# A graph network on one core: the sum of gathered rows and edge features on TensorE instead of VectorE

## The diff under test

Rows and features are multiplied by the identity matrix into one PSUM bank per slot of the ring (banks 4 to 7), the second product accumulating on the first. ScalarE's Relu reads that bank and writes `rows`. VectorE's addition and its waits for the gathers and the features are gone from `edge_sum`; TensorE has these waits instead.

```diff
@@ -587,6 +587,16 @@
+        def add_features(pe, i, r):
+
+            pe.wait_ge(gathered[r], i * (16 * CHUNKS) + 16 * CHUNKS)
+            pe.wait_ge(features_loaded[r], i * 16 + 16)
+            pe.wait_ge(multiplied, i * RING + (r + 1))
+            sums = banks[4 + r][:, 0:CHUNKS * D]
+            pe.matmul(sums, ident[:, :], rows[:, r, :, :].rearrange("p j d -> p (j d)"), start=True, stop=False)
+            pe.matmul(sums, ident[:, :], features[:, r, :, :].rearrange("p j d -> p (j d)"),
+                      start=False, stop=True).then_inc(summed, 1)
+
         def multiply(pe, i, r, features_too=False, two_banks=False):
@@ -635,7 +645,8 @@
                         def message(i, r):
                             if with_features:
                                 act.wait_ge(summed, i * RING + (r + 1))
-                                act.activation(rows[:, r, :, :], rows[:, r, :, :], ACT.Relu)\
+                                act.activation(rows[:, r, :, :], banks[4 + r][:, 0:CHUNKS * D]
+                                               .rearrange("p (j d) -> p j d", d=D), ACT.Relu)\
                                     .then_inc(messages_ready, 1)
@@ -652,6 +663,8 @@
                         pe.sem_inc(multiplied, RING)
                         with pe.Fori(0, ROUNDS) as i:
                             for r in range(RING):
+                                if with_features:
+                                    add_features(pe, i, r)
                                 multiply(pe, i, r, with_features)
@@ -661,11 +674,6 @@
                             for r in range(RING + SELECTS - 1):
                                 if r < RING:
                                     select_destinations(dve, i, r, not with_features)
-                                if r < RING and with_features:
-                                    dve.wait_ge(gathered[r], i * (16 * CHUNKS) + 16 * CHUNKS)
-                                    dve.wait_ge(features_loaded[r], i * 16 + 16)
-                                    dve.tensor_tensor(rows[:, r, :, :], rows[:, r, :, :], features[:, r, :, :],
-                                                      ALU.add).then_inc(summed, 1)
                                 if r >= SELECTS - 1:
                                     add_window(dve, i, r - (SELECTS - 1), 0)
```

## What the kernel has to compute

```python
edge_index = jnp.stack([src, dst])
h = jnp.maximum(_layernorm(x, axis=-1), 0.0)
x = x + _L0_gnn_ref(h, L0_gnn_w, L0_gnn_b, src, dst, edge_weight)
...
h = jnp.maximum(_layernorm(x, axis=-1), 0.0)
x = x + _L3_gnn_ref(h, edge_attr_48, src, dst, L3_gnn_eps)

def _L3_gnn_ref(node_feat, edge_feat, src, dst, eps):
    m = jax.nn.relu(node_feat[src] + edge_feat)
    neigh = jax.ops.segment_sum(m, dst, num_segments=N_NODES)
    return (1.0 + eps[0]) * node_feat + neigh
```

## Baseline

| | |
|---|---|
| median of 3 runs | 11928.48 us (11927.64 to 11931.17) |
| the profiled execution | 11930.12 us, span 11928.3 us |
| TensorE's granted clock, mean | 0.802 of full speed |
| busy: PE, PEld | 8100.5 us (68%), 6460.8 us (54%) |
| busy: DVE, ACT, POOL | 4309.3 us (36%), 2219.8 us (19%), 7860.5 us (66%) |
| the gathers (L573), POOL | 7968 in 7652.8 us, 960 ns each |
| the addition of features (L667), DVE | 404 in 228.3 us, 565 ns each |

### Its profile

How to read it: one execution, slowest core, us unless ns; L and a number is a source line. 1 busy time by engine, 2 the same in 40 slices (tenths; PEclk the granted TensorE clock), 3 DMA queues, 4 the chain that set the end, 5 groups by cost and what they waited for, 6 DMA issues and landing times. The chain is left out here.

```text
span 11928.3 us, 232309 instructions
## 1 busy us (share of the span) xinstructions
PE 8100.5 (68%) x82262; PEld 6460.8 (54%) x82262; DVE 4309.3 (36%) x18178; ACT 2219.8 (19%) x5620; POOL 7860.5 (66%) x8150
## 2 busy tenths in 40 slices
PE   5999999999899998999989999811111111111112
PEld 4999999999666665666666666511111111111111
DVE  7777777777422222222222222222222222222222
ACT  3555555555100000000000000000000000000000
POOL 3444444444477776777777777677777777777776
PEclk8999999999899998999999999855555555555555
DMA  2444444444599997999989999711111111111111
GB/s 99 155 156 156 155 156 154 150 153 155 187 296 297 297 295 232 296 297 295 296 253 296 296 296 296 217 38 38 38 38 38 38 38 38 38 38 38 39 39 39
DMA packets 1141811, 1929.36 MB, mean 162 GB/s; under 512 B 164004, under 2 KB 1119859, under 8 KB 1121068
## 3 DMA queue, kind: packets, MB, share of 16 engines
q1 hardware_dynamic: 880501, 1717.33, 42.7%
q0 software_dynamic: 259872, 200.52, 8.3%
q10 hardware_dynamic: 790, 2.55, 0.1%
HBM read 1500.59 MB, written 419.16 MB: 161 GB/s over the span
## 5 line engine op out<-in xcount | busy, mean ns | idle before, releaser
L573 POOL DMA_INDIRECT rows<-h_rows,src_idx x7968 | 7652.8, 960 | 3175.0 <-issue 2387.6
L736 PE MATMUL bank<-arena,h_sb 128*48 128x224 f32 x21168 | 4081.9, 353 | 87.7 <-DMA arena<-dense 87.7
L600 PE MATMUL bank<-select,rows 128*48 128x64 f32 x15936 | 1407.4, 258 | 3463.3 <-DVE acc L613 2374.8
L736 PEld LDWEIGHTS bank<-arena,h_sb 128*48 128x48 f32 x21168 | 2577.7, 123 | 1435.5 <-DMA arena<-dense 88.2
L600 PEld LDWEIGHTS bank<-select,rows 128*48 128x48 f32 x15936 | 1302.4, 155 | 3598.5 <-issue 3520.5
L1005 ACT ACTIVATE arena<-bank 128x392 f32<-128x392 f32 x2016 | 1636.0, 931 | 1208.7 <-PE bank L991 1204.6
L584 DVE TENSOR_SCALAR select<-iota_now,dst_w 128x64 f32<-128x64 f32 x7968 | 1727.4, 313 | 120.4 <-issue 79.4
L1015 PE MATMUL bank<-arena,h_sb 128*48 128x56 f32 x28224 | 1592.2, 216 | 0.5 <-DVE acc L1027 0.4
L1015 PEld LDWEIGHTS bank<-arena,h_sb 128*48 128x48 f32 x28224 | 1475.4, 125 | 87.6 <-issue 6.4
L976 DVE TENSOR_SCALAR arena<-iota,arena 128x128 f32<-128x128 f32 x4032 | 1422.6, 354 | 116.4 <-issue 110.8
L613 DVE TENSOR_TENSOR acc<-acc,bank 48x64 f32 x996 | 212.7, 214 | 3304.5 <-PE bank L600 2915.5
(11 more groups left out here) (113 smaller groups left out, 760.7 us busy)
## 6 DMA issues: line engine op xcount, KB each, us to landing
arena<-dense SPq DMA_DIRECT2D x1512, 784.0 KB
dense<-arena SPq DMA_DIRECT2D x144, 2744.0 KB
rows<-h_rows,src_idx POOLq DMA_INDIRECT x7968
arena<-edge_attr SPq DMA_DIRECT2D x402, 192.0 KB, 2.4
h_rows<-h_sb SPq DMA_DIRECT2D x10, 1176.0 KB
x_sb<-x ACTq DMA_DIRECT2D x1, 2058.0 KB
out<-x_sb SPq DMA_DIRECT2D x2, 1029.0 KB
arena<-dst SPq DMA_DIRECT2D x3, 512.0 KB
```

Source lines behind the costliest of these rows:

```text
L573: pool.indirect_dma_start(rows[:, r, j, :], None, h_dram[:, :], bass.IndirectOffsetOnAxis(ap=src_idx[:, r, j:j + 1], axis=0),).then_inc(ga ...
L600: last = pe.matmul(bank[0:D, 0:WINDOW], rows[:, r, j, :], select[:, r % SELECTS, j, :], start=(j == 0), stop=(j == CHUNKS - 1))
L736: last = pe.matmul(banks[4][0:D, 0:WIDE], h_sb[:, b * LOW + l, :], piece[:, l, :, :], start=(b == 0 and l == 0), stop=(b == PIECES - 1 and ...
```

## Timing with the edit

New time over old: 0.9918, so faster.

| | before | after |
|---|---|---|
| median | 11928.06 us (11924.47 to 11931.17, 4 runs) | 11826.58 us (11824.43 to 11835.06, 4 runs) |
| profiled execution: time, span | 11930.12, 11928.3 us | 11835.06, 11833.3 us |
| PE busy | 8100.5 us (68%) | 9192.3 us (78%) |
| DVE busy | 4309.3 us (36%) | 4052.4 us (34%) |
| POOL busy | 7860.5 us (66%) | 7766.5 us (66%) |

The ratio of after to before is 0.9918, 95% interval 0.9906 to 0.9931: 101.5 us less by the medians, where 98 were forecast.

A forecast was written before the change was run, and what follows sets the result against it. GpSimd's gathers were taken to bound the last edge pass: 11928.5 us, less 100 for gathers no longer held up, plus 2 for the last slot, gives 11830 us. Expected range: 11812 to 11865 us in 8 cases of 10.

The forecast's parts named there:

- GpSimd's issue of gathers bounds the pass: Last edge pass: GpSimd issues 3,232 indirect gathers one after the other, 0.30 us between them; nothing else sets the pace.
- the addition and its two reads of SBUF were the cause: Last edge pass: VectorE's 0.56 us addition, reading two SBUF operands, keeps a gather out, which then takes 1.30 us.
- The rival, that the landing of the rows made the gather long: Last edge pass: landing rows, not the addition, lengthen the gather; time stays at 11931 us; within 0.2% had chance 0.10.
- the step that one gather in each slot is long: Last edge pass: once per slot, in 404 slots, the gather beginning 0.08 us after the addition takes 1.30 us.
- The sum: Gathers of the last edge pass go back to about 947 ns: 3,232 x 0.031 = 100 us less.
- TensorE's products are hidden: Each slot but the last: two identity products take 2.9 us, the chain 5.8 us of a period of about 10 us.
- The price at the end: Last slot of the pass: the products' 2.9 us stand in for the addition's 0.56 us, 2.3 us more.
- The other way out, a chain of 11 us on TensorE: Last edge pass: TensorE, waiting for ScalarE, sets the pace instead of GpSimd; 12190 us; slower by over 0.2% had 0.04.

## Looking back

### Why the prediction was right, and where a step was off

The main cause of the measured outcome: in the kernel before, VectorE's addition of 128x384 fp32 elements with both operands in SBUF began, when a slot's rows had landed, 0.05 to 0.23 us ahead of one of GpSimd's gathers, and held that gather up until it was done. 314 gathers of 3,232 lasted 1.15 to 1.33 us instead of 0.95, 100 us together, and GpSimd's gathers set the pace of the last pass. After the change no gather is above 1.1 us, and the gathers of the pass take 98.0 us less.

- That GpSimd's issue of gathers bounds the pass was right. Its gathers follow each other 0.30 us apart before and after, their mean falls from 978 to 948 ns, and doubling TensorE's identity products leaves the gathers of the pass at 4042 us, against 4048 with them once.
- That the addition and its two reads of SBUF were the cause was read from the order of starts in the trace, and the runs show it. An idle addition of two SBUF operands, put back on VectorE with the sum left on TensorE, brings back 235 long gathers and 84 us in the pass (11923.4 us). The old addition with one operand brought into PSUM, as long and as early, has no long gather (11831.2 us). The rival, that the landing of the rows made the gather long, falls: with that operand in PSUM the addition, released by the same landing, began more than 0.045 us ahead of a gather in 104 slots, and with the sum on TensorE its first product did so in 134, and none of these gathers is long.
- Off was the step that one gather in each slot is long. It is 314 slots of 404 in that trace, and 218 in another execution of the same kernel that took 28 us less. Where the gather begins first, or at most 0.045 us behind the addition, it keeps its 0.95 us (90 slots of the first trace). The sum didn't suffer, since it was taken from the mean of all gathers (31 ns times 3,232) and not from 0.35 us times 404, which would have given 141 us. The size of the gain is that of the runs timed with the change, and it is luck that the trace behind the forecast was of the same kind: with 218 long gathers the kernel before has only 74.5 us to win back. The change itself was not timed beside those later runs, so its gain there isn't known; two other ways of taking the collision away (one operand in PSUM, and the addition behind the selection) took 64.7 and 71.7 us off the kernel before that was timed beside them, by the medians.
- That TensorE's products are hidden was right: 2.9 us for two, 5.5 us for the slot's chain where 5.8 were worked out, of a period of 10.02 us.
- The price at the end was mis-sized: 2.3 us for one last slot were forecast, 5.1 us were measured. The last two slots are padded, and both wait for the features that are loaded last, so two chains run bare, one after the other: the second sum starts 5.4 us after the first where it was 2.6, and from there to the last window it is 5.5 us where it was 4.0. (The last scatter product takes 1.06 us and not 1.91, as the granted clock has risen from 0.50 to 1.00 by then; else it would be more.) With no sum at all the stretch behind the last gather is 6.1 us shorter than with the products.
- The other way out, a chain of 11 us on TensorE, did not come: even with both products twice the kernel took 11835.4 us. Its price was also worked out too low: 11 us are 1.0 us over the period of 10.0 that the gathers set after the change, and 404 times that on 11830 us is about 12230 us and not 12190.

The gain owes nothing to TensorE. With the same addition on VectorE, only behind the building of a slot's one-hot matrices once its rows have landed, the kernel took 11830.5 us, where the kernel before took 11902.2 us beside it.

### What to carry to other kernels

Where GpSimd sets the pace, look in its timeline for single instructions that are longer than their neighbours, and at what another engine began just ahead of them: the mean hides that the loss sits in one gather of ten. Then try first to change the order of starts: here that added no work, and the stretch behind the last gather stayed at 38.9 us. Reading one of the two operands from PSUM (42.5 us there) and moving the work to another engine (43.9 us) took the long gathers away as well, and their price shows where the pipeline drains. Work out such a gain from the mean over the whole pass, not from the worst case times the slots.

### What the runs showed of the hardware

- A gather (one indirect DMA of 128 rows) that begins 0.05 to 0.23 us after the start of an addition of two SBUF operands ends about 0.82 us after the addition's end: it takes 1.30 us when it begins 0.08 us after, 1.19 us when it begins 0.19 us after. One that begins 0 to 0.045 us after the addition takes 0.95 us, and then the addition grows, from 0.56 to between 0.59 and 0.63 us; one that begins 0.03 us or more ahead of it takes 0.95 us and leaves it at 0.56 us (four gathers are an exception, see the third point).
- So it isn't the whole gather that keeps others out. The Trainium skill says in "SBUF — State Buffer", section "Summary: rules for kernel authors", that when VectorE has two SBUF inputs while GpSimd's operation reads SBUF, the second one to issue is blocked until the first finishes. The addition did hold the gather up until its end, but where the gather came first, or up to 0.045 us behind, its 0.95 us cost the addition 0.08 us at most; here the measurement decides. That a gather reads its indices early and needs SBUF only then would fit, but was not tried.
- VectorE's selections (128x64, one SBUF tensor and two scalars) ran beside gathers in every pass. After the change 64 of the pass's 3,232 gathers last 0.98 us or more by the timeline, the longest 1.08, and all 3,232 together last 8 us more than gathers of 0.945 us would; more than that the selections can't have cost. Where the selections ran directly ahead of the addition, four gathers took 1.43 us though they began 0.06 us ahead of the addition; why was not tried either.
- The same code ahead of the last pass reached its first gather between 7741.7 and 7752.9 us in the profiles, so single profiles can't tell a few microseconds apart by their whole time; the length of the pass in them can.
